# Gated attention loop: the next pair's decays ahead of this pair's scores, VectorE's extra work in other gaps, three deviation buffers

## The chip, the core and the metric

The kernel runs on one core of a Trainium2 chip. A core has a matrix engine (TensorE, PE in the rows), three engines for elementwise work (VectorE or DVE, ScalarE or ACT, GpSimd or POOL) and DMA queues. Each engine works through its own list of instructions in order; between engines there are only semaphores, so an instruction that waits holds up everything behind it on its engine. TensorE writes to PSUM, which is eight banks of 128 x 512 words. The metric is the device time of one execution in microseconds. Before the change it is 798.95 us (median of 3 runs, 793.87 to 803.24).

## The reference, cut to what matters

Six layers follow one another on x of shape (8, 256, 256): linear attention, cross attention, a low-rank feed-forward, causal linear attention, gated attention, and a mixture of 14 experts. The change touches the fifth. For each of 8 batches and 8 heads (head size 32):

```
log_D[s,t] = log_f_cum[s] - log_f_cum[t] + ig[t]     (t <= s, else -inf)
D  = exp(log_D - max_t log_D)
C  = (q k^T / sqrt(32)) * D
normalizer = max(|sum_t C|, exp(-max_log_D))
h  = (C / (normalizer + 1e-6)) v
h_norm = (h - mean(h)) / sqrt(var(h) + 1e-5) * norm_w   (mean, var over the 32 of a head)
x  = x + h_norm
```

Since the normalised h does not depend on a common factor, except through the 1e-5, the kernel never divides by the normalizer: it subtracts the mean by way of centred values, and adds 1e-5 times the squared normalizer to the variance.

## The kernel before, in words

`gated_attention` first makes the gates for all batches, and then runs the loop that is changed. The loop goes over 8 batches, and in a batch over 4 pairs of heads. `over_batches` writes the loop out flat: for each engine it has a list of phases with a lag, and in step s a phase with lag k works on batch s - k. The lists set the order on each engine; nothing reorders them later.

For one pair of heads:

- TensorE, `attend(pair)`: `scores` makes k q^T of the pair in `b_qk` (line 1846: for each head a matmul of 32 rows by 256 columns, and one of 128 columns for the second half of the keys). `b_qk` is one buffer, so `scores` waits (`s_ct`) until VectorE has used the scores of the pair before. `decays` (line 1832, two matmuls of 32 rows by 384 columns) and `mask` (line 1838, two bf16 matmuls of the full array) make the exponents of the *following* pair in one of two buffers `b_d`. The heads of a pair and of the following pair lie in different quarters of the 128 rows.
- ScalarE, `attend(pair)`: four exponentials (line 1944) turn the exponents of the following pair into `dt`.
- VectorE, `decayed(pair)`: two scalar_tensor_tensor (line 2024, one for each head) multiply scores by `dt` into `ct`. Below they are called the products.
- TensorE, `values` (line 1860, 16 matmuls for 4 heads, twice in a batch) multiplies `ct` by the values; ScalarE copies the result (`copy_o`, line 1950); TensorE turns it over (`turn_o`, line 1870); ScalarE copies that into the deviations `d` (`deviations`, line 1955).

The normalisation of a batch follows on VectorE and GpSimd, in steps between the products: `last_dimension` (lines 2036 to 2043: the normalizer, the last component, and the squared normalizer), `squares` on ScalarE (line 1961), `variance` (lines 2048, 2051), the power -0.5 on GpSimd (`deviation`, line 2107), `finish` (line 2059, d times that power), the weight on GpSimd (`weigh`, line 2112), and `add` to x (line 2064). VectorE's list before has, after the products of pair 0, 1, 2 and 3: `finish` of the batch with lag 3, `last_dimension` (lag 2), `add` (lag 3), `variance` (lag 2). The deviations have two buffers.

At the end of the loop the first two batches of the next stage's LayerNorm are done ahead (`norm_ahead`): VectorE's statistics (lines 233 to 240) behind `variance` of batch 6, GpSimd's power (line 271) just ahead of `deviation` of batch 7, and VectorE's normalisation (line 252) at `before_last`, just ahead of the phase with the greatest lag for batch 7. The next stage starts when all engines have ended this one.

Of the kernel before, what the change touches and what calls it, by code (L numbers as in the profile page):

```python
# [18 lines left out]
ALU = mybir.AluOpType  # L19
ACT = mybir.ActivationFunctionType  # L20
AX = mybir.AxisListType

P = 128
# [1684 lines left out]
def gated_attention(c, x, w):  # L1708
# [24 lines left out]
    v32 = c.take([P, TT, H, HD])  # L1733
    oT = c.take([P, QUADS, S])
    norm, scaled, squared, ssq, var, rr = [c.take([P, NT * H]) for _ in range(6)]
    d = c.take([P, 2, NT, H, HD])
    sq = c.take([P, NT * H, HD])
    ln.shift = c.take([P, 2, NT])

# [19 lines left out]
    def tensor(pe):  # L1759
# [75 lines left out]
        def mask(b, pair):  # L1835
            for j in range(2):
                diagonal = b_d[pair % 2][j][:, :].rearrange("p (a b) -> p a b", b=P)[:, 0:3:2, :]
                pe.matmul(diagonal, ident_bf[:, :], c.masked[:, :, :], start=False, stop=True,  # L1838
                          skip_group_check=True).then_inc(s_d, 1)

        def scores(b, pair, t, j):
            h = 2 * pair + j
            if t == 0 and j == 0:
                wait(pe, s_ct, b * H + 2 * pair)
            k, q = columns(b, h, t * P, (t + 1) * P)
            ins = pe.matmul(b_qk[j][:, t * S:t * S + S - t * P], k, q, start=True, stop=True)  # L1846
            if t == 1:
                ins.then_inc(s_qk, 1)
# [24 lines left out]
        def attend(pair):  # L1873
            def phase(b, par):
                following = None if isinstance(b, int) and b == NB - 1 and pair == PAIRS - 1 else \
                    (b + (pair + 1) // PAIRS, (pair + 1) % PAIRS)
                for j in range(2):
                    scores(b, pair, 0, j)
                if following:
                    for j in range(2):  # L1880
                        decays(*following, j)
                for j in range(2):
                    scores(b, pair, 1, j)
                if following:
                    mask(*following)
            return phase

        pe.wait_ge(s_v32, 6)
# [9 lines left out]
    def scalar(act):  # L1898
        wait_weights(act, w, "ga")

        normalise = ln.scalar(act, x, s_xT)

        def copy_x(i):
            act.wait_ge(s_xT, i + 1)
            b = IN_PAIRS[i]
            act.activation(xnT[:, :, b * S:(b + 1) * S], b_turn[i % 2][:, :].rearrange("p (n s) -> p n s", n=NC),
                           ACT.Copy).then_inc(s_xnT, 1)

        for i in range(2):
            normalise(i, i % 2)  # L1910
        for i in range(NB):
            copy_x(i)
            if i + 2 < NB:
                normalise(i + 2, i % 2)

        def take_values(b):
            act.wait_ge(s_v, b + 1)
            act.activation(v32[:, b * NT:(b + 1) * NT, :, 0:HD - 1],
                           b_v[b % 4][:, :].rearrange("p (t h d) -> p t h d", t=NT, h=H)[:, :, :, 0:HD - 1],
                           ACT.Copy).then_inc(s_v32, 1)  # L1920

        act.wait_ge(s_gb, 3)
        act.activation(e[G:P, :], neg[G:P, :], ACT.Exp).then_inc(s_act, 1)
        act.wait_ge(s_act, 1)
        act.activation(lsig[G:P, :], e[G:P, :], ACT.Ln, bias=1.0).then_inc(s_act, 1)
        act.wait_ge(s_sel, 1)
        for b in range(4):
            take_values(b)
        act.wait_ge(s_m, 1)
        act.activation(en[:, :], fm[:, :], ACT.Exp, scale=-1.0).then_inc(s_act, 1)  # L1930
        for b in range(4, 6):
            take_values(b)
        act.wait_ge(s_gT, 1)

        def decays(b, pair):
            for j in range(2):
                h = 2 * pair + j
                act.wait_ge(s_d, b * H + h + 1)
                wait(act, s_ct, b * H + h + 1 - DT_RING)
                bank, row = b_d[pair % 2][j], b * H + h  # L1940
                slot = dt[:, h % DT_RING, :]
                for k, cols in enumerate((slice(0, S), slice(S, 3 * P))):
                    bias = gT[:, k, row:row + 1] if isinstance(b, int) else gT[:, k, bass.ds(row, 1)]
                    ins = act.activation(slot[:, cols], bank[:, cols], ACT.Exp, bias=bias)  # L1944
                ins.then_inc(s_dt, 1)

        def copy_o(b, par):
            act.wait_ge(s_pv, b * QUADS + QUADS)
            wait(act, s_on, b)
            act.activation(oT[:, :, :], b_o[:, :].rearrange("p (n s) -> p n s", n=QUADS), ACT.Copy).then_inc(s_oT, 1)  # L1950

        def deviations(b, par):
            act.wait_ge(s_on, b + 1)
            wait(act, s_add, b - 1)
            act.activation(d[:, par].rearrange("p t h d -> p (t h d)"), b_on[:, :], ACT.Copy).then_inc(s_dev, 1)

        def squares(b, par):
            act.wait_ge(s_dev, b + 1)
            act.wait_ge(s_last, b + 1)
            wait(act, s_ssq, b)  # L1960
            act.activation(sq[:, :, :], d[:, par].rearrange("p t h d -> p (t h) d"), ACT.Square).then_inc(s_sq, 1)

        def attend(pair):
            def phase(b, par):
                if not (isinstance(b, int) and b == NB - 1 and pair == PAIRS - 1):
                    decays(b + (pair + 1) // PAIRS, (pair + 1) % PAIRS)
            return phase

        decays(0, 0)
        for b in range(6, NB):  # L1970
            take_values(b)
        over_batches(act, [(1, attend(0)), (2, copy_o), (1, attend(1)), (2, deviations), (1, attend(2)), (2, squares),
                           (1, attend(3))], depth=NB)

    def vector(dve):
        wait_weights(dve, w, "ga")
# [54 lines left out]
        def last_dimension(b, par):  # L2031
            n_ch.start(b)
            rows = slice(b * H, (b + 1) * H) if isinstance(b, int) else bass.ds(b * H, H)
            dve.wait_ge(s_dev, b + 1)
            total = d[:, par, :, :, HD - 1]
            n_ch.mark(dve.scalar_tensor_tensor(out=by_t(norm), in0=total, scalar=-1.0, in1=enT[:, :, rows], op0=ALU.mult,
                                               op1=ALU.max))
            dve.wait_ge(s_nch, n_ch.base + 1)
            n_ch.link(dve.tensor_tensor(by_t(norm), total, by_t(norm), ALU.max))
            dve.tensor_reduce(d[:, par, :, :, HD - 1], d[:, par, :, :, 0:HD - 1], AX.X, ALU.add,  # L2040
                              negate=True).then_inc(s_last, 1)
            n_ch.link(dve.tensor_scalar(scaled, norm, EPS, LN_EPS ** 0.5, ALU.add, ALU.mult))
            n_ch.link(dve.tensor_tensor(squared, scaled, scaled, ALU.mult))
            n_ch.end()

        def variance(b, par):
            dve.wait_ge(s_sq, b + 1)
            dve.tensor_reduce(ssq, sq[:, :, :], AX.X, ALU.add).then_inc(s_ssq, 1)
            dve.wait_ge(s_ssq, b + 1)
            wait(dve, s_rr, b)  # L2050
            dve.scalar_tensor_tensor(out=var, in0=ssq, scalar=1.0 / HD, in1=squared, op0=ALU.mult,  # L2051
                                     op1=ALU.add).then_inc(s_var, 1)
            if isinstance(b, int) and b == NB - 2:
                norm_ahead(c, dve, x, (s_add, AHEAD), parts=(0,))()

        def finish(b, par):
            dve.wait_ge(s_rr, b + 1)
            y = d[:, par].rearrange("p t h d -> p (t h) d")
            dve.tensor_tensor(y, y, rr.unsqueeze(2).broadcast_to([P, NT * H, HD]), ALU.mult).then_inc(s_y, 1)

        def add(b, par):
            dve.wait_ge(s_z, b + 1)
            xb = batch_of(x, b)
            dve.tensor_tensor(xb, xb, d[:, par].rearrange("p t h d -> p t (h d)"), ALU.add).then_inc(s_add, 1)

        over_batches(dve, [(1, decayed(0)), (3, finish), (1, decayed(1)), (2, last_dimension), (1, decayed(2)), (3, add),
                           (1, decayed(3)), (2, variance)], depth=NB,
                     before_last=norm_ahead(c, dve, x, (s_add, AHEAD), parts=(1,)))

    def gpsimd(pool):  # L2070
# [37 lines left out]

        def weigh(b, par):
            pool.wait_ge(s_y, b + 1)  # L2110
            z = d[:, par].rearrange("p t h d -> p t (h d)")
            pool.tensor_tensor(z, z, w.norm_w[:, :].unsqueeze(1).broadcast_to([P, NT, D]), ALU.mult).then_inc(s_z, 1)

        over_batches(pool, [(0, deviation), (0, weigh)], depth=NB, before_last=norm_ahead(c, pool, x))
# [534 lines left out]
```

## Time and profile before

| what | value |
|---|---|
| median of 3 runs | 798.95 us |
| profiled execution | 796.77 us, its span 794.9 us |
| loop, from the first scores to the last products | 443.06 to 521.34 us |
| end of the stage, from the last products to the last `add` | 521.34 to 535.30 us |
| busy over the span | PE 81%, VectorE 61%, ScalarE 44%, GpSimd 36% |

A profile's row of the timeline reads: start, duration, engine, line of the kernel, operation, tiles written and read, shape, count; in brackets the engine's idle time just before and what ended it. Rows of one line that follow one another are merged, with their count. PEld is the loading of a matmul's weights. A matmul in f32 shows as two records, so 8 records of line 1846 are the four score matmuls of a pair.

### The profile page before, as it was taken

The page shows a single profiled execution, that of the slowest core. Times are in us where ns is not written, and L with a number is a line of the kernel's source. Part 1 is how long each engine was busy: PE and PEld are TensorE (multiplying, and loading weights), DVE is VectorE, ACT ScalarE, POOL GpSimd, SP SyncE. Part 2 cuts the span into 40 slices and gives each one's busy share as a digit, 9 for nine tenths or more (in the row PEclk, how much of TensorE's full clock was granted, in tenths as well). Part 3 has the DMA queues.
Part 4 walks back from the last instruction along what each step waited for, and adds up shares of the span by engine and source line. Part 5 has one row for each costly group of instructions (what it writes and reads, how often), then busy time and mean ns, then how long its engine had stood idle before and what let it go on. Part 6 is the DMA issues. An engine that isn't in the chain of part 4 may idle for free.

```text
span 794.9 us, 16239 instructions
## 1 busy us (share of the span) xinstructions
PE 641.9 (81%) x4845; PEld 502.1 (63%) x4846; DVE 486.9 (61%) x1632; ACT 349.5 (44%) x874; POOL 285.0 (36%) x371
## 2 busy tenths in 40 slices
PE   4878996799999997997878766729179999999950
PEld 2556675467777764666655544419169999999940
DVE  3668883777777754546774477773853545555526
ACT  1333344156666665663237666625004443443320
POOL 4471212222333324221123043353023555555535
PEclk9898998699999999999999999965559999999985
DMA  8500008766666302400100000009901212212227
GB/s 277 116 1 2 0 0 113 86 84 82 83 81 82 45 4 82 185 1 16 25 14 1 2 2 1 2 0 330 347 21 48 68 60 64 64 57 66 59 59 264
DMA packets 52637, 57.43 MB, mean 72 GB/s; under 512 B 10105, under 2 KB 46398, under 8 KB 52448
## 3 DMA queue, kind: packets, MB, share of 16 engines
q1 hardware_dynamic: 45312, 44.28, 25.0%
q0 software_dynamic: 5088, 10.30, 4.4%
q10 hardware_dynamic: 2176, 2.10, 0.8%
q8 instruction: 30, 0.49, 0.3%
q14 instruction: 31, 0.25, 0.1%
HBM read 34.44 MB, written 10.09 MB: 56 GB/s over the span
## 4 chain that ended last, share of the span: by engine, by line
PE 49%; DVE 14%; issue 8%; POOL 4%; DMA 3%; ACT 3%; POOLq 1%; DVEq 0%; SPq 0%; ACTq 0%
PE bank L2310 10%; PE bank L2320 10%; POOL work L2107 3%; PE bank L1846 2%; DVE work L2024 2%; PE bank L1453 2%; PE bank L2288 2%; PE bank L353 2%; PE bank L2265 2%; PE bank L1004 2%; PE bank L972 2%; PE bank L1077 2%; PE bank L1463 1%; DMA work<-work 1%; PE bank L1056 1%
## 5 line engine op out<-in xcount | busy, mean ns | idle before, releaser
L2367 ACT ACTIVATE work<-bank,early 128x128 f32<-128x128 f32 x180 | 51.5, 369 | 94.6 <-PE bank L2310 94.5
L2310 PE MATMUL bank<-early 128*128 128x128 f32 x720 | 89.3, 278 | 0.0
L2310 PEld LDWEIGHTS bank<-early 128*128 128x128 f32 x720 | 85.6, 195 | 0.1
L2320 PE MATMUL bank<-work 128*128 x360 | 85.1, 380 | 0.7 <-ACT work L2367 0.7
L2531 POOL DMA_INDIRECT results<-work x45 | 50.5, 1122 | 63.4 <-DVE work L2495 63.4
L1166 ACT ACTIVATE work<-bank 128x384 f32<-128x384 f32 x128 | 59.6, 490 | 26.7 <-PE bank L1061 26.0
L2320 PEld LDWEIGHTS bank<-work 128*128 128x128 f32 x360 | 65.0, 190 | 8.0 <-issue 0.9
L2522 POOL DMA_INDIRECT early<-normalised,work x45 | 44.8, 995 | 59.7 <-DVE work L2476 40.0
L1264 DVE CUSTOM_DVE_ANT_0 work<-bank,causal 128x128 f32<-128x128 f32 x128 | 36.5, 285 | 33.3 <-PE bank L1045 31.7
L1944 ACT ACTIVATE work<-bank,work 128x256 f32<-128x256 f32 (+1 forms) x128 | 43.4, 422 | 25.8 <-PE bank L1838 25.8
L1266 DVE CUSTOM_DVE_ANT_0 work<-bank,causal 128x256 f32<-128x256 f32 x128 | 53.7, 420 | 0.2 <-issue 0.2
L353 PE MATMUL bank<-ident,work 128*128 128x128 f32 x224 | 36.6, 289 | 18.4 <-DVE work L252 7.2
L271 POOL TENSOR_TENSOR work<-work,minus_half 128x2 f32<-128x2 f32 x26 | 18.3, 707 | 90.4 <-DVE work L240 90.4
L2482 DVE COPY early<-work 128x1024 f32 x45 | 31.2, 694 | 31.0 <-PE bank L2310 19.4
L1846 PE MATMUL bank<-work,early 32*128 32x256 f32 (+1 forms) x256 | 29.5, 347 | 23.3 <-DVE work L2024 22.4
L2107 POOL TENSOR_TENSOR work<-work,minus_half 128x16 f32<-128x16 f32 x8 | 23.3, 2918 | 67.2 <-DVE work L2051 67.2
L2490 DVE TENSOR_TENSOR early<-bank,early 128x256 f32<-128x256 f32 x45 | 19.1, 425 | 45.6 <-PE bank L2320 45.6
L353 PEld LDWEIGHTS bank<-ident,work 128*128 128x128 f32 x224 | 26.2, 146 | 26.5 <-issue 19.4
L1846 PEld LDWEIGHTS bank<-work,early 32*128 32x128 f32 x256 | 21.9, 184 | 32.9 <-DVE work L2024 30.9
L2024 DVE SCALAR_TENSOR_TENSOR work<-bank,work 128x384 f32<-128x384 f32 x64 | 32.7, 552 | 15.5 <-PE bank L1846 15.2
L233 DVE BATCH_NORM_STATS2 work<-x 128x6 f32<-128x256 f32 (+1 forms) x96 | 35.7, 414 | 9.2 <-DMA x<-in_x 5.6
L1328 POOL TENSOR_TENSOR work<-work 128x512 bf16<-128x512 f32 x16 | 18.6, 1161 | 51.4 <-ACT work L1137 51.4
(325 smaller groups left out, 1614.8 us busy)
## 6 DMA issues: line engine op xcount, KB each, us to landing
work<-work SPq DMA_DIRECT2D x96, 128.0 KB, 4.8
work<-in_L_ffn_w SPq DMA_DIRECT2D x2, 3584.0 KB, 30.7
work<-in_L_ffn_w SPq DMA_DIRECT2D x1, 5120.0 KB, 17.1
work<-results SPq DMA_DIRECT2D x16, 256.0 KB, 6.0
early<-in_ctx_T SPq DMA_DIRECT2D x2, 1024.0 KB, 11.0
work<-in_L_ffn_w SPq DMA_DIRECT2D x1, 2048.0 KB, 11.0
normalised<-early ACTq DMA_DIRECT2D x8, 256.0 KB, 7.4
out<-x SPq DMA_DIRECT2D x8, 256.0 KB, 2.2
```

What stands on the lines that cost most here:

```text
L353: ins = pe.transpose(bank[:, c * S + t * P:c * S + (t + 1) * P], src[:, t, c * P:(c + 1) * P], ident[:, :])
L1166: act.activation(pt[:, n % PT_RING, :], b_st[i % 2][:, 0:3 * P], ACT.Exp, scale=SCALE).then_inc(s_exp, 1)
L1266: dve.tensor_tensor_reduce(out=junk[:, i % 2, P:3 * P], in0=bank[:, P:3 * P], in1=c.causal[:, P:3 * P], scale=1.0, scalar=NEG, op0=ALU.mul ...
L1846: ins = pe.matmul(b_qk[j][:, t * S:t * S + S - t * P], k, q, start=True, stop=True)
L1944: ins = act.activation(slot[:, cols], bank[:, cols], ACT.Exp, bias=bias)
L2024: dve.scalar_tensor_tensor(out=ct[:, h % CT_RING, :], in0=b_qk[j][:, 0:3 * P], scalar=SCALE, in1=dt[:, h % DT_RING, :], op0=ALU.mult, op1= ...
L2107: pool.tensor_tensor(rr, var, c.minus_half[:, 0:NT * H], ALU.pow).then_inc(s_rr, 1)
L2310: ins = pe.matmul(b_h[par][:, f * P:(f + 1) * P], b_.w1s[:, par, n, f * P:(f + 1) * P], b_.xsT[:, par, n, :], start=(n == 0), stop=(n == N ...
L2320: ins = pe.matmul(b_o[par][:, 0:D], b_.hT[:, par, f, :], w2[:, bass.ds(e, 1), f, :].rearrange("p a d -> p (a d)"), start=(f == 0), stop=(f ...
L2367: ins = act.activation(b_.hT[:, par, f, :], banks[2 + par][:, f * P:(f + 1) * P], ACT.Gelu, bias=b_.b1T[:, bass.ds(e, 1), f])
L2522: pool.indirect_dma_start(b_.rows[:, j % ROWS_RING, :], None, xd, bass.IndirectOffsetOnAxis(ap=b_.token[:, j:j + 1], axis=0)).then_inc(s_r ...
L2531: pool.indirect_dma_start(ys, bass.IndirectOffsetOnAxis(ap=b_.dest[:, j:j + 1], axis=0), b_.res[:, j % 2], None, bounds_check=2 * N_TOK - ...
```

## The change

On TensorE `decays` and `mask` of the following pair now stand ahead of `scores` of this pair, and the four score matmuls stand together. On VectorE the gaps behind the products of pair 0, 1, 2 and 3 now hold `variance` (lag 3), `add` (lag 4), `last_dimension` (lag 2) without its last two operations, and these two (`norm_squared`, lag 2) with `finish` (lag 3). The deviations get a third buffer. On ScalarE `squares` moves behind the exponentials of the last pair. VectorE's statistics ahead for the next stage stand behind `variance` of batch 7 instead of batch 6.

```diff
-    d = c.take([P, 2, NT, H, HD])
+    D_RING = 3
+    d = c.take([P, D_RING, NT, H, HD])
...
             def phase(b, par):
                 following = None if isinstance(b, int) and b == NB - 1 and pair == PAIRS - 1 else \
                     (b + (pair + 1) // PAIRS, (pair + 1) % PAIRS)
-                for j in range(2):
-                    scores(b, pair, 0, j)
                 if following:
                     for j in range(2):
                         decays(*following, j)
-                for j in range(2):
-                    scores(b, pair, 1, j)
-                if following:
                     mask(*following)
+                for t in range(NT):
+                    for j in range(2):
+                        scores(b, pair, t, j)
             return phase
...
         def deviations(b, par):
             act.wait_ge(s_on, b + 1)
-            wait(act, s_add, b - 1)
-            act.activation(d[:, par].rearrange("p t h d -> p (t h d)"), b_on[:, :], ACT.Copy).then_inc(s_dev, 1)
+            wait(act, s_add, b + 1 - D_RING)
+            act.activation(d[:, b % D_RING].rearrange("p t h d -> p (t h d)"), b_on[:, :], ACT.Copy).then_inc(s_dev, 1)
...
-        over_batches(act, [(1, attend(0)), (2, copy_o), (1, attend(1)), (2, deviations), (1, attend(2)), (2, squares),
-                           (1, attend(3))], depth=NB)
+        over_batches(act, [(1, attend(0)), (2, copy_o), (1, attend(1)), (2, deviations), (1, attend(2)), (1, attend(3)),
+                           (2, squares)], depth=NB)
...
-            dve.tensor_reduce(d[:, par, :, :, HD - 1], d[:, par, :, :, 0:HD - 1], AX.X, ALU.add,
+            dve.tensor_reduce(d[:, b % D_RING, :, :, HD - 1], d[:, b % D_RING, :, :, 0:HD - 1], AX.X, ALU.add,
                               negate=True).then_inc(s_last, 1)
+
+        def norm_squared(b, par):
             n_ch.link(dve.tensor_scalar(scaled, norm, EPS, LN_EPS ** 0.5, ALU.add, ALU.mult))
             n_ch.link(dve.tensor_tensor(squared, scaled, scaled, ALU.mult))
             n_ch.end()
...
-            if isinstance(b, int) and b == NB - 2:
+            if isinstance(b, int) and b == NB - 1:
                 norm_ahead(c, dve, x, (s_add, AHEAD), parts=(0,))()
...
-        over_batches(dve, [(1, decayed(0)), (3, finish), (1, decayed(1)), (2, last_dimension), (1, decayed(2)), (3, add),
-                           (1, decayed(3)), (2, variance)], depth=NB,
+        over_batches(dve, [(1, decayed(0)), (3, variance), (1, decayed(1)), (4, add), (1, decayed(2)), (2, last_dimension),
+                           (1, decayed(3)), (2, norm_squared), (3, finish)], depth=NB,
                      before_last=norm_ahead(c, dve, x, (s_add, AHEAD), parts=(1,)))
```

The first place is TensorE in the middle of the loop, from the turning over of one batch to the products' values of the next pairs. Before, with line 1846 the scores, 1832 the decays, 1838 the mask, 1860 the values, 1870 the turning over:

```order
L1870 MATMUL bank<-ident,work 128x128 x4
L1846 MATMUL bank<-work,early 128x256 x2
L1832 MATMUL bank<-work 128x384 x2
L1846 MATMUL bank<-work,early 128x128 x2
L1838 MATMUL bank<-masked,ident_bf 128x2x128 x2
L1860 MATMUL bank<-work 32x256 x4
L1860 MATMUL bank<-work 32x128 x4
L1846 MATMUL bank<-work,early 128x256 x2
L1832 MATMUL bank<-work 128x384 x2
L1846 MATMUL bank<-work,early 128x128 x2
L1838 MATMUL bank<-masked,ident_bf 128x2x128 x2
```

After the change the lines are one further down: 1847 the scores, 1833 the decays, 1839 the mask, 1861 the values, 1871 the turning over.

```order
L1871 MATMUL bank<-ident,work 128x128 x4
L1833 MATMUL bank<-work 128x384 x2
L1839 MATMUL bank<-masked,ident_bf 128x2x128 x2
L1847 MATMUL bank<-work,early 128x256 x2
L1847 MATMUL bank<-work,early 128x128 x2
L1861 MATMUL bank<-work 32x256 x4
L1861 MATMUL bank<-work 32x128 x4
L1833 MATMUL bank<-work 128x384 x2
L1839 MATMUL bank<-masked,ident_bf 128x2x128 x2
L1847 MATMUL bank<-work,early 128x256 x2
L1847 MATMUL bank<-work,early 128x128 x2
```

The decays no longer stand between the two halves of the scores; decays and mask stand between the values (or the turning over) and the scores, so scores that VectorE waits for have both ahead of them.

The second place is VectorE's end of the stage. Before, from `variance` of batch 6 (its line 2051) to `finish` of batch 6 (line 2059) and `last_dimension` of batch 7, with the statistics ahead (lines 233 to 240) between them:

```order
L2051 SCALAR_TENSOR_TENSOR work<-work 128x16
L233 BN_STATS work<-x 128x6 x2
L237 BN_AGGR work<-work 128x2 x2
L240 TENSOR_SCALAR work<-work 128x2
L233 BN_STATS work<-x 128x6 x2
L237 BN_AGGR work<-work 128x2 x2
L240 TENSOR_SCALAR work<-work 128x2
L2059 TENSOR_TENSOR work<-work 128x512
L2036 SCALAR_TENSOR_TENSOR work<-work 128x16
```

After the change, from `variance` of batch 7 (lines 2049 and 2052) to the last `add` (line 2065; the one above is that of batch 6, and line 2060 is `finish` of batch 7):

```order
L2049 TENSOR_REDUCE work<-work 128x16
L2052 SCALAR_TENSOR_TENSOR work<-work 128x16
L233 BN_STATS work<-x 128x6 x2
L237 BN_AGGR work<-work 128x2 x2
L240 TENSOR_SCALAR work<-work 128x2
L233 BN_STATS work<-x 128x6 x2
L237 BN_AGGR work<-work 128x2 x2
L240 TENSOR_SCALAR work<-work 128x2
L2065 TENSOR_TENSOR x<-x,work 128x512
L2060 TENSOR_TENSOR work<-work 128x512
L252 TENSOR_SCALAR work<-x,work 128x256 x4
L2065 TENSOR_TENSOR x<-x,work 128x512
```

The statistics moved behind the last variance, and the normalisation ahead (line 252) between the last `finish` and the last `add`. GpSimd's list has the same order before and after. Its end, from `weigh` of batch 6 to `weigh` of batch 7 by the lines of the changed kernel:

```order
L2113 TENSOR_TENSOR work<-work,early 128x512
L271 TENSOR_TENSOR work<-work,minus_half 128x2 x2
L2108 TENSOR_TENSOR work<-work,minus_half 128x16
L2113 TENSOR_TENSOR work<-work,early 128x512
```

The two powers of the next stage (line 271), which wait for VectorE's statistics, stand ahead of the power of batch 7 (line 2108, before the change line 2107).

## Rows read from the trace of the kernel before

**Rows 1.** Chain of waits, starts of batches 0 to 2, then batch 3: start us, us, what.
```profile
443.06 0.48 PE bank L1846 x2
...
451.39 0.49 PE bank L1846 x2
...
461.08 0.48 PE bank L1846 x2
...
472.04 2.92 POOL work L2107
```

**Rows 2.** Timeline, VectorE's and GpSimd's steps of batch 3, and turning over (columns above).
```profile
474.14 0.39 PE L1838 MATMUL bank<-masked,ident_bf 128*128 128x256 bf16 x2
...
474.37 0.60 PE L1870 MATMUL bank<-ident,work 128*128 128x128 f32 x4
...
474.98 0.69 DVE L2059 TENSOR_TENSOR work<-work 128x512 f32<-128x512 f32 x1 [1.75 <-POOL work L2107]
...
475.75 1.09 POOL L2112 TENSOR_TENSOR work<-work,early 128x512 f32<-128x512 f32 x1 [0.80 <-DVE work L2059]
```

**Rows 3.** Timeline, the first pair of batch 3 and the start of the next pair.
```profile
471.21 0.48 PE L1846 MATMUL bank<-work,early 32*128 32x256 f32 x2 [0.81 <-DVE work L2024]
...
471.23 0.59 PE L1832 MATMUL bank<-work 32*128 32x384 f32 x2
...
472.07 0.39 PE L1838 MATMUL bank<-masked,ident_bf 128*128 128x256 bf16 x2
472.20 1.02 DVE L2024 SCALAR_TENSOR_TENSOR work<-bank,work 128x384 f32<-128x384 f32 x2 [0.24 <-PE bank L1846]
...
472.39 1.36 ACT L1944 ACTIVATE work<-bank,work 128x256 f32<-128x256 f32 x4 [0.71 <-PE bank L1838]
472.40 0.86 PE L1860 MATMUL bank<-work 128*32 128x256 f32 x16
...
473.28 0.48 PE L1846 MATMUL bank<-work,early 32*128 32x256 f32 x2
```

**Rows 4.** Timeline before the loop: decays alone, and the mask behind them.
```profile
439.37 0.91 PE L1832 MATMUL bank<-work 32*128 32x384 f32 x4 [0.63 <-DVE work L2013]
440.21 0.11 PEld L1838 LDWEIGHTS bank<-masked,ident_bf 128*128 128x128 bf16 x2 [0.55 <-issue]
```

**Rows 5.** Timeline, the last pair of all: scores alone, products, first half of `variance`.
```profile
519.37 0.92 PE L1846 MATMUL bank<-work,early 32*128 32x256 f32 x8 [0.49 <-DVE work L2024]
520.32 1.02 DVE L2024 SCALAR_TENSOR_TENSOR work<-bank,work 128x384 f32<-128x384 f32 x2 [0.41 <-PE bank L1846]
521.26 0.68 DVE L2048 TENSOR_REDUCE work<-work 128x16 f32<-128x512 f32 x1
```

**Rows 6.** Stretches: batch 3, next stage to its experts. us, PE PEld DVE ACT POOL busy, PEclk.
```profile
471.20:481.25 10.05, 7.02 (x92) 4.51 (x92) 7.44 (x18) 6.93 (x20) 3.99 (x2) 1.00 0.01 2
...
535.30:595.00 59.70, 36.97 (x180) 35.68 (x181) 34.56 (x110) 12.17 (x23) 11.27 (x25) 0.50 0.67 230
```

**Rows 7.** Timeline, VectorE and GpSimd at the end of the stage.
```profile
522.06 0.74 DVE L233 BATCH_NORM_STATS2 work<-x 128x6 f32<-128x256 f32 x2
...
524.40 0.17 DVE L240 TENSOR_SCALAR work<-work 128x2 f32<-128x2 f32 x1
...
525.98 1.07 DVE L2039 TENSOR_TENSOR work<-work 128x16 f32<-128x16 f32 x1
526.98 1.36 POOL L271 TENSOR_TENSOR work<-work,minus_half 128x2 f32<-128x2 f32 x2
...
529.52 1.38 DVE L252 TENSOR_SCALAR work<-x,work 128x256 f32<-128x256 f32 x4
529.68 3.00 POOL L2107 TENSOR_TENSOR work<-work,minus_half 128x16 f32<-128x16 f32 x1 [1.34 <-DVE work L2051]
```

**Rows 8.** Timeline of an earlier stage: line 252 beside a tensor_tensor of GpSimd.
```profile
315.17 1.29 POOL L1528 TENSOR_TENSOR x<-x,early 128x256 f32 x2
315.24 1.37 DVE L252 TENSOR_SCALAR work<-x,work 128x256 f32<-128x256 f32 x2 [0.81 <-POOL work L271]
```

More of the change, by code:

```diff
@@ L1960, in squares @@
             wait(act, s_ssq, b)
-            act.activation(sq[:, :, :], d[:, par].rearrange("p t h d -> p (t h) d"), ACT.Square).then_inc(s_sq, 1)
+            act.activation(sq[:, :, :], d[:, b % D_RING].rearrange("p t h d -> p (t h) d"), ACT.Square).then_inc(s_sq, 1)
         def attend(pair):
@@ L2034, in last_dimension @@
             dve.wait_ge(s_dev, b + 1)
-            total = d[:, par, :, :, HD - 1]
+            total = d[:, b % D_RING, :, :, HD - 1]
             n_ch.mark(dve.scalar_tensor_tensor(out=by_t(norm), in0=total, scalar=-1.0, in1=enT[:, :, rows], op0=ALU.mult,
@@ L2057, in finish @@
             dve.wait_ge(s_rr, b + 1)
-            y = d[:, par].rearrange("p t h d -> p (t h) d")
+            y = d[:, b % D_RING].rearrange("p t h d -> p (t h) d")
             dve.tensor_tensor(y, y, rr.unsqueeze(2).broadcast_to([P, NT * H, HD]), ALU.mult).then_inc(s_y, 1)
@@ L2063, in add @@
             xb = batch_of(x, b)
-            dve.tensor_tensor(xb, xb, d[:, par].rearrange("p t h d -> p t (h d)"), ALU.add).then_inc(s_add, 1)
-        over_batches(dve, [(1, decayed(0)), (3, finish), (1, decayed(1)), (2, last_dimension), (1, decayed(2)), (3, add),
-                           (1, decayed(3)), (2, variance)], depth=NB,
+            dve.tensor_tensor(xb, xb, d[:, b % D_RING].rearrange("p t h d -> p t (h d)"), ALU.add).then_inc(s_add, 1)
+        over_batches(dve, [(1, decayed(0)), (3, variance), (1, decayed(1)), (4, add), (1, decayed(2)), (2, last_dimension),
+                           (1, decayed(3)), (2, norm_squared), (3, finish)], depth=NB,
                      before_last=norm_ahead(c, dve, x, (s_add, AHEAD), parts=(1,)))
@@ L2110, in weigh @@
             pool.wait_ge(s_y, b + 1)
-            z = d[:, par].rearrange("p t h d -> p t (h d)")
+            z = d[:, b % D_RING].rearrange("p t h d -> p t (h d)")
             pool.tensor_tensor(z, z, w.norm_w[:, :].unsqueeze(1).broadcast_to([P, NT, D]), ALU.mult).then_inc(s_z, 1)
```

## The prediction

> **What bounds the kernel now.** The change lies in one stage, so I read that stage. The chain of waits comes first [rows 1]. It gives the starts of batches 0, 1 and 2 at 443.06, 451.39 and 461.08, that is 8.33 us for batch 0 and 9.69 for batch 1; the timeline puts the start of batch 3 at 471.21 [rows 3], so batch 2 takes 10.13. From there a batch takes 10.05 [rows 6]. In every full batch the chain passes through GpSimd's power, 2.92 us [rows 1]. The timeline shows why [rows 2]: `finish` stands behind the first pair's products in VectorE's list, one pair after `variance`, and VectorE sits idle 1.75 us for the power. TensorE waits behind that: it needs the products before it may write new scores.
>
> The timeline of a single pair is the second view [rows 3]. Scores start at 471.21, decays at 471.23: the four matmuls of 32 rows run side by side. The mask starts at 472.07, the values at 472.40, and the products at 472.20, 0.99 after the scores. They end at 473.22, and the next scores start 0.06 later. A pair without further waits thus takes 2.07 us, and four of them 8.28, against 10.05. This 1.8 us a batch is what the change can reach for on VectorE.
>
> The stretches are the third view [rows 6]: in a batch VectorE is busy 7.44 us, TensorE 7.02, ScalarE 6.93. No engine looks full. But TensorE's 7.02 holds only while decays run beside scores.
>
> **TensorE's new order.** I cost it by blocks, each from its start to the start of what follows.
> - Scores alone, as in the last pair [rows 5]: products start 0.95 after them (instead of 0.99). Their records span 0.92.
> - Decays alone: 439.37 to the mask at 440.21, so 0.84 [rows 4].
> - Mask: 472.07 to the values at 472.40, so 0.33 [rows 3].
> - Where the shape of the matmuls changes, the next block starts shortly ahead of the modelled end of the one before: decays end at 440.28 and the mask starts at 440.21 [rows 4]; the mask ends at 472.46 and the values start at 472.40 [rows 3]. That is 0.07 and 0.06 early. Taking 0.07 for switches that no row shows, scores count 0.92 - 0.07 = 0.85, values 0.86 - 0.07 = 0.79 [rows 3], turning over 0.60 - 0.07 = 0.53 [rows 2].
>
> Decays of the following pair use the same quarters of the rows as the scores just issued, and the full-array mask stands between them and the next scores, so nothing in this order runs side by side. From one pair's scores to the next TensorE needs 0.85 + 0.84 + 0.33 = 2.02 with nothing between, 2.81 with values (twice in a batch), 2.55 with turning over (once). VectorE's path is 0.95 + 1.02 + 0.06 = 2.03. The larger one counts each time: 2.03 + 2.81 + 2.55 + 2.81 = **10.20 us a batch**. The wait for the power goes, and TensorE is late next: scores that VectorE has released stand behind values, decays and mask.
>
> The other engines fit. VectorE's gaps are the pair periods less 1.02: 1.79, 1.53, 1.79 and 1.01. Its other work is 7.44 less four times 1.02, 3.4 us in all, and the tightest gap holds `finish` at 0.69 [rows 2] and two operations on 16 columns. Four exponentials take 1.36 from just after the mask [rows 3], and must be done 2.8 us or more later. The power of 2.92 now has three pairs. The third buffer lets `add` come a batch later and ScalarE's copy wait for an `add` already done; its cost is nothing, covered by that batch of distance.
>
> **The loop's sum.** Start: TensorE waits for the values until 443.06; the decays and mask of pair 1 now stand ahead of the first scores, +0.84 + 0.33 = +1.17. Batch 0 has one group of values and no turning over: 3 x 2.03 + 2.81 = 8.90. Batches 1 to 6: 6 x 10.20 = 61.20. Batch 7 has no decays at its end: 2.81 + 2.55 + 2.03, then 0.95 + 1.02 to the end of the products, 9.36. Together 80.63, against 521.34 - 443.06 = 78.28 before: **+2.35 us**. The early batches lose, since they never waited for the power; the full ones gain nothing.
>
> **The stage's end.** Call the end of the last products T; before, the stage ends at T + 13.96. GpSimd's order is unchanged: `weigh` of batch 5 and 6, the two powers of the next stage, the power of batch 7. Those two need VectorE's statistics, which now stand behind `variance` of batch 7.
> - `norm_squared`, two small operations, and `finish` of batch 5, 0.69, take about 1.05, and `weigh` runs T + 1.15 to 2.25 (1.09, 0.08 after `finish` [rows 2]).
> - `variance` of batch 6 is held at its second operation until `weigh` ends: beside `weigh`, a small VectorE operation on two SBUF inputs took 1.07 [rows 7]. The power then runs T + 2.4 to 5.3, `finish` of batch 6 to 6.05, `weigh` 6.1 to 7.2, and `variance` of batch 7 ends at 7.25.
> - The statistics take 522.06 to 524.57, 2.5 us [rows 7]: T + 9.75. The second power of the next stage, 0.68: 10.45. The power of batch 7, 3.0 [rows 7]: 13.4; before, it ended at 532.68, T + 11.34.
> - `finish` to 14.1, `weigh` 14.2 to 15.3. The normalisation ahead, 1.38 for four operations [rows 7], formerly lay beside the power; now it stands between `finish` and `add`. Two such operations beside GpSimd's tensor_tensor took 1.37, twice their usual, and ended just after it [rows 8], so three of the four run after `weigh`: 16.35. `add`, as long as `finish`, 0.69: T + 17.0, or **+3.05 us**.
>
> If neither hold happens, the same steps give T + 15.75, +1.8. If the powers of the next stage cost no wait, the power of batch 7 starts where `variance` ends, and the end falls about where it was, 0. These are the bounds of the term; I take +3.05, since both holds have a row.
>
> **Total.** The profiled execution took 796.77, its span 794.9, the rest outside it is unchanged. 796.77 + 2.35 + 3.05 = 802.2; I say **802**. The median of the runs shown, 798.95, is 2.2 above the profiled one; their spread of 9.4 is wider than the effect. What a measurement here tells from no change is about 1%, 8 us.
>
> **Rivals.**
> - *Switches cost less.* The turning over starts 0.23 after a mask [rows 2], not 0.33: without a change of shape 0.10 is saved. If the three unmeasured switches of a late pair were so cheap, it would take 2.51 or 2.25, a batch 2.03 + 2.51 + 2.25 + 2.51 = 9.30, and the loop would lose 6 x 0.90, and 0.3, 0.5 and 0.2 in batch 0, batch 7 and the start: 6.4 us. 802.2 - 6.4 = 795.8, or 794.5 with the low bound of the end. Against it, both measured switches of shape cost the 0.10. Chance 0.15.
> - *VectorE bounds the loop.* The 7.02 us of TensorE in 10.05 [rows 6] speak for it: if most of the new decays hid beside other matmuls, each pair would take 2.03, a batch 8.12. Then 6 x 2.08, 0.8 in batch 0 and 1.3 in batch 7 go: 802.2 - 14.6 = 787.6. Against it, decays and scores of one quarter of the rows cannot overlap, and the mask takes the whole array. Chance 0.07.
> - *A full drain at every switch; slower.* If a block started only at the end of the one before, the place is TensorE's three unmeasured switches in each late pair (scores to values or turning over, that to decays, mask to scores), the price 0.07 each: +0.21 for late pairs and, through the two switches of a pair with nothing between, 2.16 instead of 2.03. A batch becomes 10.96, the loop 6 x 0.76 + 0.6 + 0.5 + 0.1 = 5.8 longer: **808**. It passes 1% from about 0.03 a switch on. Against it, both switches with a row started before the end. Chance 0.13. The Trainium skill, "TensorEngine Tiling (Array Packing)", Key Properties, says that changing the tiling mode drains TensorE. By a complete drain the sum would be this rival's 808; the two measured switches agree that it costs, with a start 0.06 to 0.07 ahead of the modelled end.
> - *The end does not grow*, since the statistics find time earlier: 802.2 - 3.05 = 799.2. Chance 0.08.
> - *The change does not do what it says*: excluded by the order of the built program, which shows both moves.
> - My forecast: 0.57.
>
> The clock could add a little to any of these. In the loop it is 1.00, 2.4 GHz [rows 6]; from the end of the stage to the experts it is 0.50, 1.2 GHz, TensorE having gone idle [rows 6]. TensorE goes idle after the last batch in both orders, so I count nothing.
>
> **Numbers.** Slower than 808 or so is reached by the drain and by the upper end of my own sum with the spread of the runs: slower 0.17. Faster by over 1% needs the second rival: 0.07, and 0.01 of the first. The rest, 0.75, is within 1%. The range goes from the first rival's 794.5 to the drain's 808: 794 to 808; outside lie the second rival and the far end of the third.
>
> **What would show it.** In the profile after: TensorE's idle time ahead of the scores nearly gone in pairs 1 to 3, with values, decays, mask and scores end to end, and 2.8 us from scores to scores there; a batch at 10.2 us, batch 0 at 8.9; the first scores 1.17 later; `finish` never waiting for the power inside the loop. At the end, GpSimd's two powers of the next stage between `weigh` of batch 6 and the last power, waiting for VectorE, and line 252 stretched beside the last `weigh`; 17 us from the last products to the last `add`. I would be wrong if scores start within 2.1 us of one another where values lie between, or if the products start much later than 0.95 after their scores.

## The result and the profile after

The changed kernel takes 804.0 us (median of 20 runs), against 796.8 us for the kernel before in the same comparison. The ratio is 1.0071, with a 95% interval of 1.0051 to 1.0092; two of the 20 runs after, at 865 us, were in a slow state of the chip and are left out of it. That is about 5.7 us longer (4.1 to 7.3), under the 1% that I called no change, and clearly not a gain. The forecast was a sum of +5.4 us.

The profiled execution after has a span of 797.3 us, only 2.4 above that of before, although the changed stage is 6.3 us longer: the loop starts at 438.92 here and at 443.06 before, and these 4.1 us were gained in stages that the change does not touch. So the stage is compared by its own length. In the table the loop counts from the first scores before, and from the first decays after.

| stretch | before | forecast | after |
|---|---|---|---|
| loop, from the first decays or scores to the last products | 78.28 | 80.63 | 81.04 |
| a full batch | 10.05 | 10.20 | 10.25 |
| end of the stage, to the last `add` | 13.96 | 17.0 | 17.51 |

The chain of waits of the profile after, in batch 3 (start, duration, what), to be compared with [rows 1] and [rows 3]. Lines of the kernel are one further down: 1847 the scores, 1861 the values, 1833 the decays, 1839 the mask, 1871 the turning over, 2023 the products.

```profile
468.94 0.56 DVE work L2023
...
469.54 0.92 PE bank L1847 x8
470.46 0.79 PE bank L1861 x16
471.25 0.84 PE bank L1833 x4
472.09 0.32 PE bank L1839 x2
472.42 0.85 PE bank L1847 x8
473.27 0.59 PE bank L1871 x4
473.86 0.84 PE bank L1833 x4
474.70 0.33 PE bank L1839 x2
475.02 0.85 PE bank L1847 x8
...
477.83 0.90 PE bank L1847 x8
...
479.79 0.48 PE bank L1847
```

GpSimd's power is gone from the chain, and TensorE stands there end to end: scores, values, decays, mask, scores. The blocks are the ones of the sum: 0.85, 0.79, 0.84, 0.33; only the turning over takes 0.59 instead of 0.53. VectorE enters the chain once a batch, behind the last pair, where nothing stands between two scores. As a stretch the same batch reads as follows, to be compared with [rows 6] (us; busy time of PE, PEld, DVE, ACT, POOL; granted clock; share and GB/s of DMA):

```profile
469.54:479.79 10.25, 10.12 (x92) 5.55 (x93) 7.33 (x18) 7.09 (x20) 3.99 (x2) 1.00 0.01 2
```

TensorE went from 7.02 us busy to 10.12, with the same number of matmuls. VectorE's work is about as long as before, 7.33 against 7.44.

The end of the stage, by the timeline of VectorE and GpSimd after, to be compared with [rows 7]. Lines 2052 and 2060 are the second operation of `variance` and `finish`, 2065 `add`, 2108 the power, 2113 `weigh`, 271 the power of the next stage:

```profile
521.05 1.09 POOL L2113 TENSOR_TENSOR work<-work,early 128x512 f32<-128x512 f32 x1 [4.75 <-DVE work L2060]
521.61 0.57 DVE L2052 SCALAR_TENSOR_TENSOR work<-work 128x16 f32<-128x16 f32 x1
522.18 0.69 DVE L2065 TENSOR_TENSOR x<-x,work 128x512 f32<-128x512 f32 x1
522.25 3.38 POOL L2108 TENSOR_TENSOR work<-work,minus_half 128x16 f32<-128x16 f32 x1
...
527.06 0.57 DVE L2052 SCALAR_TENSOR_TENSOR work<-work 128x16 f32<-128x16 f32 x1
...
529.88 0.17 DVE L240 TENSOR_SCALAR work<-work 128x2 f32<-128x2 f32 x1
529.96 0.68 DVE L2065 TENSOR_TENSOR x<-x,work 128x512 f32<-128x512 f32 x1
530.13 1.07 POOL L271 TENSOR_TENSOR work<-work,minus_half 128x2 f32<-128x2 f32 x1 [0.51 <-DVE work L240]
531.17 2.90 POOL L2108 TENSOR_TENSOR work<-work,minus_half 128x16 f32<-128x16 f32 x1
534.11 0.69 DVE L2060 TENSOR_TENSOR work<-work 128x512 f32<-128x512 f32 x1 [3.46 <-POOL work L2108]
534.72 2.15 DVE L252 TENSOR_SCALAR work<-x,work 128x256 f32<-128x256 f32 x4
534.88 1.20 POOL L2113 TENSOR_TENSOR work<-work,early 128x512 f32<-128x512 f32 x1 [0.81 <-DVE work L2060]
536.79 0.68 DVE L2065 TENSOR_TENSOR x<-x,work 128x512 f32<-128x512 f32 x1
```

The last power (line 2108) starts at 531.17, behind the second power of the next stage, which waited for VectorE's statistics until 530.13. The last `variance` had ended at 527.63. And line 252 takes 2.15 us beside `weigh` where it took 1.38 [rows 7]. The last products end at 519.96, so the stage ends 17.51 us later.

### The profile page after: what moved, and what is told of

Read it like the earlier page. It is cut to its first block, busy times and chain, and to the rows that moved or that the text cites. A ratio compares the mean times of both kernels' runs of the same rounds, so it can differ in the third digit from the quotient of the medians.

```text
span 797.3 us, 16238 instructions
## 1 busy us (share of the span) xinstructions
PE 661.6 (83%) x4845; PEld 508.1 (64%) x4846; DVE 486.9 (61%) x1632; ACT 350.8 (44%) x874; POOL 286.5 (36%) x371
## 4 chain that ended last, share of the span: by engine, by line
PE 53%; DVE 12%; issue 7%; DMA 3%; POOL 3%; ACT 2%; POOLq 0%; DVEq 0%; SPq 0%; ACTq 0%
PE bank L2311 10%; PE bank L2321 9%; PE bank L1847 3%; PE bank L1833 3%; PE bank L1453 2%; PE bank L2289 2%; PE bank L2266 2%; PE bank L1004 2%; PE bank L972 2%; PE bank L1077 1%; PE bank L1463 1%; PE bank L1861 1%; PE bank L353 1%; DMA work<-work 1%; PE bank L1056 1%
## 5 line engine op out<-in xcount | busy, mean ns | idle before, releaser
L252 DVE TENSOR_SCALAR work<-x,work 128x256 f32<-128x256 f32 (+1 forms) x52 | 28.5, 589 | 15.1 <-POOL work L271 14.9
L1056 PE MATMUL bank<-work 99*128 99x256 bf16 x128 | 35.2, 275 | 1.3 <-ACT work L1166 0.6
```

What stands on the lines that cost most here:

```text
L1056: pe.matmul(bank[:, 0:S], k6[0:top, ring, g, 0:P], q6[0:top, ring, g, :], start=True, stop=False, skip_group_check=True)
```

## The experiments

Theory: the loop lost because decays and scores no longer run side by side, so TensorE's blocks add up and bound it; VectorE's new list by itself is a gain of about 12 us that TensorE hides. The end lost because the next stage's statistics, and so GpSimd's powers, came onto the path. Main rivals: VectorE's list, or the longer lags, caused both.

**TensorE's order of before, the rest as changed.**

```diff
+                for j in range(2):
+                    scores(b, pair, 0, j)
                 if following:
                     for j in range(2):
                         decays(*following, j)
+                for j in range(2):
+                    scores(b, pair, 1, j)
+                if following:
                     mask(*following)
-                for t in range(NT):
-                    for j in range(2):
-                        scores(b, pair, t, j)
```

> The changed kernel with TensorE's order of before (scores, decays, scores, mask); VectorE's new gaps and the three buffers stay. My theory, that the new TensorE order makes decays and scores run one after the other and so makes TensorE the bound: without it every pair takes the 2.07 us of an undisturbed pair before, a batch 8.3 us, the loop 66 to 67 us instead of 81.0 (78.3 before); the end of the stage stays at 17.5 us. 12 less in the loop and 3.5 more at the end make about 788, ratio 0.989. The rival, that VectorE's work bounds the loop whatever TensorE's order: the loop stays above 78 us and the time at 800 or more.

Measured: ratio 0.9886 (0.9845 to 0.9927), median 790.73. The loop takes 68.67 us, the end 17.51. The loop is about 2 us above what was expected, and batch 0 holds that; the columns are those of the stretch above, for batches 0 and 3:

```profile
443.96:454.75 10.79, 8.50 (x73) 5.04 (x73) 4.09 (x8) 4.96 (x15) 0.00 (x0) 0.68 0.01 2
...
471.34:479.62 8.28, 7.03 (x94) 4.52 (x94) 7.35 (x18) 6.93 (x20) 3.99 (x2) 1.00 0.01 2
```

In batch 0 of this execution the granted clock was 0.68 on the mean, so in part 1.2 GHz. In the execution before, batch 0 takes 8.33 us [rows 1] at a clock of 1.00, with the same work of TensorE ahead of the loop; why the clock fell here is open. A full batch takes 8.28, as forecast for VectorE's new list. So VectorE's list is the gain that the change could have had, and TensorE's order takes it all away.

**TensorE's new order alone.** The lines of TensorE's `phase` in the diff of the change, put into the kernel before. It ran twice, the second time for its rows, since in the first profile the granted clock was 0.51 in the loop (447.10 to 587.30).

> The kernel before with TensorE's new order alone. My theory: late pairs of 2.81 and 2.60 us come together with the wait for the power, which stays; a batch takes 10.2 in the early batches and 10.4 from batch 2 on, the loop about 82 us against 78.3; the end of the stage stays at 14.0. About 4 more, ratio 1.005. The rival, that the loop's loss in the changed kernel came from VectorE's list: the loop stays at 78 us, ratio 1.000.

> The kernel before with TensorE's new order alone, run again for its rows. My theory as before: batches of 10.2 to 10.4 us from batch 1 on, loop about 82 us from the first decays, end of the stage 14.0 us. The rival: loop 78 us.

Measured: ratio 1.0036 (1.0008 to 1.0064), median 798.97; the second run 798.05 against 798.16 of one run before. The loop takes 81.82 us, the end 13.97. A batch (stretch of batch 3, then VectorE in it):

```profile
472.42:482.70 10.28, 10.14 (x92) 5.55 (x93) 7.43 (x18) 7.14 (x20) 4.00 (x2) 1.00 0.01 2
```
```profile
476.19 0.69 DVE L2057 TENSOR_TENSOR work<-work 128x512 f32<-128x512 f32 x1 [1.79 <-POOL work L2105]
```

TensorE's order alone reproduces the loop of the changed kernel, with VectorE still waiting 1.79 us for the power in each full batch. At 81.82 against 81.04 VectorE's whole new list is worth 0.8 us behind this TensorE. The loop came out as the theory has it, and the ratio of 1.005 that was expected lies within the interval.

**Decays ahead, the mask behind the scores.** One call moved in the changed kernel:

```diff
                 if following:
                     for j in range(2):
                         decays(*following, j)
-                    mask(*following)
                 for t in range(NT):
                     for j in range(2):
                         scores(b, pair, t, j)
+                if following:
+                    mask(*following)
```

> The changed kernel with decays still ahead of this pair's scores, but the mask behind the scores. My theory: what cost time was the full-array mask and the change of shape between decays and scores; with decays and scores next to each other, in different quarters of the rows, they run side by side again, pairs take 2.03 to 2.1 us, the loop 65 to 67 us, ratio 0.988. The rival, that decays cost their 0.84 us wherever they stand ahead of scores that VectorE waits for: late pairs stay at 2.6 to 2.8 us and the loop at 80 us or more.

Measured: ratio 0.9883 (0.9848 to 0.9918), median 787.1. The loop takes 65.13 us, and a pair in it 2.03. TensorE's timeline, from one pair to the next, with values between them, and VectorE's products beside it:

```profile
465.35 0.92 PE L1847 MATMUL bank<-work,early 32*128 32x256 f32 x8
466.20 0.39 PE L1839 MATMUL bank<-masked,ident_bf 128*128 128x256 bf16 x2
466.52 0.86 PE L1861 MATMUL bank<-work 128*32 128x256 f32 x16
467.31 0.59 PE L1833 MATMUL bank<-work 32*128 32x384 f32 x2
467.38 0.48 PE L1847 MATMUL bank<-work,early 32*128 32x256 f32 x2
```
```profile
466.30 1.02 DVE L2024 SCALAR_TENSOR_TENSOR work<-bank,work 128x384 f32<-128x384 f32 x2
```

Decays start at 467.31, scores 0.07 later, as soon as VectorE's products (467.32) allow: the two run side by side again, and values and mask fit into the wait. In the one pair of a batch with neither values nor turning over behind it, the decays run alone, from 464.50 to the scores at 465.35, which just fits. The rival, that decays ahead of the scores cost their own time, falls. What cost time was the full-array mask between the two.

**VectorE's old list with this order.** Decays, the scores together, then the mask, as in the run ahead, in the kernel before.

> The kernel before with decays ahead, scores together and the mask behind them: TensorE's better order, and VectorE's old list. My theory: the wait for GpSimd's power bounds the full batches, and TensorE's order gives only the 0.04 us between 0.99 and 0.95 in the pairs that are not held by it; loop 77.5 to 78 us, the end of the stage 14.0. The rival, that the gain with the mask behind came from TensorE's order itself: loop 70 us or less.

Measured: loop 77.89 us, end 13.96, one run of 794.12 (a single run, so the stage is compared and not the time). VectorE waits for the power as before:

```profile
472.57 0.69 DVE L2058 TENSOR_TENSOR work<-work 128x512 f32<-128x512 f32 x1 [1.79 <-POOL work L2106]
```

TensorE's better order gives 0.4 us without VectorE's list. Both are needed: with the old list the power bounds the batch, with the mask ahead TensorE does.

**GpSimd's powers of the next stage behind the last power.** In the changed kernel:

```diff
         def weigh(b, par):
+            if isinstance(b, int) and b == NB - 1:
+                norm_ahead(c, pool, x)()
             pool.wait_ge(s_y, b + 1)
...
-        over_batches(pool, [(0, deviation), (0, weigh)], depth=NB, before_last=norm_ahead(c, pool, x))
+        over_batches(pool, [(0, deviation), (0, weigh)], depth=NB)
```

> The changed kernel, but GpSimd's two powers of the next stage stand behind the power of batch 7 instead of ahead of it. My theory of the end: the power of batch 7 then starts right behind its variance, 3.5 us earlier; the two powers take 0.6 of that back from the last weigh; the end of the stage falls from 17.5 us to 14.6, the loop stays at 81.0, ratio 1.0035 against before. The rival, that the end is longer because of the longer lags alone: it stays at 17 us.

Measured: ratio 1.0019 (0.9993 to 1.0045), median 798.53; loop 81.04, end 14.17. GpSimd's rows:

```profile
530.24 1.09 POOL L2115 TENSOR_TENSOR work<-work,early 128x512 f32<-128x512 f32 x1 [0.88 <-DVE work L2060]
531.43 2.90 POOL L2108 TENSOR_TENSOR work<-work,minus_half 128x16 f32<-128x16 f32 x1
534.29 1.36 POOL L271 TENSOR_TENSOR work<-work,minus_half 128x2 f32<-128x2 f32 x2
535.62 1.16 POOL L2115 TENSOR_TENSOR work<-work,early 128x512 f32<-128x512 f32 x1
```

The last power starts 0.10 after `weigh` of batch 6, 7.75 us after the last products instead of 11.2. The wait for the statistics is 3.3 of the 3.55 us that the end had lost, where 2.9 was expected. The lags by themselves did not delay the last power: before, it starts 8.34 after the last products (521.34 to 529.68 [rows 7]).

**The normalisation ahead of the last `finish`.** In the changed kernel VectorE's call at `before_last` moves into `finish` (shown is where it goes):

```diff
         def finish(b, par):
+            if isinstance(b, int) and b == NB - 1:
+                norm_ahead(c, dve, x, (s_add, AHEAD), parts=(1,))()
             dve.wait_ge(s_rr, b + 1)
```

> The changed kernel with the normalisation ahead in front of the last finish instead of the last add. My theory: beside the power of batch 7 it takes 1.4 us, off the path, and the add starts right behind the last weigh; the end of the stage falls from 17.5 to 16.8 us, the loop stays. The rival, that the hold beside the last weigh costs nothing because the add waits for weigh anyway: 17.5 us.

Measured: end 16.72, loop 81.04, one run of 798.5.

```profile
531.13 1.54 DVE L252 TENSOR_SCALAR work<-x,work 128x256 f32<-128x256 f32 x4
534.67 0.69 DVE L2062 TENSOR_TENSOR work<-work 128x512 f32<-128x512 f32 x1 [2.00 <-POOL work L2109]
536.56 0.69 DVE L2067 TENSOR_TENSOR x<-x,work 128x512 f32<-128x512 f32 x1 [1.20 <-POOL work L2114]
```

Line 252 now lies beside the power and off the path, and the last `add` waits for `weigh` alone: 0.8 us of the end was the hold beside `weigh`. With the 3.3 of the run ahead that makes 4.1, more than the 3.55 lost: without the wait for the statistics the last power starts 0.6 earlier than before.

**Both repairs together**: the mask behind the scores, GpSimd's powers behind the last power.

> The mask behind the scores, and GpSimd's two powers of the next stage behind the power of batch 7, both in the changed kernel. The two effects lie one after the other, so they should add: a loop of 65.1 us and an end of 14.2 us, together 79.3 against 92.2 before, 13 us less, ratio 0.984. If instead the next stage only waits longer for something else, the stage gets shorter and the time does not follow: ratio 0.988 or more.

Measured: ratio 0.9791 (0.9754 to 0.9828), median 782.41 against 798.62. Loop 65.14, end 14.17, together 79.31 against 92.24 before. A batch:

```profile
466.40:474.51 8.11, 8.11 (x94) 5.16 (x92) 7.32 (x18) 6.92 (x20) 3.99 (x2) 1.00 0.01 2
```

The stage's 12.9 us are the ones expected. The ratio is lower than the 0.984 expected, which lies outside its interval: the interval is 13.7 to 19.6 us, so it holds at least 0.8 us, and in its middle a few, that the stage does not explain. In the two profiles 1.2 us lies ahead of the loop, which starts at 441.87 here and at 443.06 before; where the rest comes from is open. This version is faster than the kernel before, and so than the changed one.

**Two deviation buffers instead of three**, in the same kernel (`D_RING = 2`).

> The same kernel as with both, with two deviation buffers instead of three. My theory: the third buffer costs and gives nothing; ScalarE's copy of a batch comes about when the add two batches earlier ends, so it waits under 0.1 us; loop 65.1 to 65.5. The rival, that the later add needs the third buffer: the copy waits for the add, the last-dimension step behind it comes late, and the loop takes 67 us or more.

Measured: loop 65.14, end 14.18, one run of 783.05. ScalarE's rows with three buffers (the run ahead) and with two, where line 1944 are the exponentials and 1955 the copy into the deviations:

```profile
469.60 1.36 ACT L1944 ACTIVATE work<-bank,work 128x256 f32<-128x256 f32 x4 [0.18 <-PE bank L1839]
470.83 0.62 ACT L1955 ACTIVATE work<-bank 128x512 f32<-128x512 f32 x1
```
```profile
471.31 1.36 ACT L1944 ACTIVATE work<-bank,work 128x256 f32<-128x256 f32 x4 [0.18 <-PE bank L1839]
472.80 0.60 ACT L1955 ACTIVATE work<-bank 128x512 f32<-128x512 f32 x1
473.34 1.36 ACT L1944 ACTIVATE work<-bank,work 128x256 f32<-128x256 f32 x4
```

With two buffers the copy waits for an `add` that ends at 472.70. It starts 1.49 us after its exponentials instead of 1.23, so it waits 0.26, more than the 0.1 expected; only the 0.18 us of slack ahead of the next exponentials is used up, and they start 2.03 after the last ones in both. So in this kernel the third buffer neither costs nor gives anything; in the changed kernel, with the mask ahead, it was not tried.

## Why the prediction was right, step by step

- *What bounds before, and what the change removes.* Right. The wait for the power costs 1.8 us a batch: with VectorE's new list and TensorE's old order a batch takes 8.28 against 10.05.
- *TensorE's blocks.* Right where they bound the loop: each block in the chain after is that of the sum, and pairs with values between take 2.81, as summed. Two were mis-sized. The turning over was forecast at 0.53 and takes 0.59, which is most of 10.25 against 10.20 a batch and of 81.04 against 80.63. Before, it stood behind the mask, of the same shape, and its weights were being loaded (474.29) ahead of its first matmul (474.37 [rows 2]) while the mask still ran; behind the scores both start at 473.20. That is the likely reason, and no run isolates it. The other is a pair with nothing between, where the forecast gave TensorE 2.02. The first pairs after show less:

```profile
440.09 0.92 PE L1847 MATMUL bank<-work,early 32*128 32x256 f32 x8
440.85 0.81 PE L1833 MATMUL bank<-work 32*128 32x384 f32 x4
441.59 0.39 PE L1839 MATMUL bank<-masked,ident_bf 128*128 128x256 bf16 x2
442.17 0.92 PE L1847 MATMUL bank<-work,early 32*128 32x256 f32 x8 [0.19 <-DVE work L2023]
```

  Scores and decays take 0.76 and 0.74 there instead of 0.85 and 0.84, and TensorE then sits idle for VectorE. The forecast's "nothing in this order runs side by side" is thus 0.2 us too strict between scores and decays. It did no harm, by luck: VectorE's 2.03 bounds that pair anyway.
- *Switches of shape.* The forecast took 0.07 us ahead of the modelled end for all, from two measured switches. After the change, scores to values, values to decays and mask to scores show the same. Scores to decays, without a change of shape, start 0.16 ahead (440.85 against an end at 441.01), so a change of shape costs about 0.09. The rival of cheap switches and the rival of a complete drain both fall. The Trainium skill, "TensorEngine Tiling (Array Packing)", Key Properties, says that a change of tiling mode drains TensorE. The rows agree in that such a change costs; no block waited for the whole modelled end of the one before.
- *VectorE as the bound.* It did not happen in the changed kernel, and it happens at once when the mask moves: 2.03 a pair, 65.1 us. The decays can hide beside the scores, as that rival had it, but only without the mask between.
- *The end.* Right in its mechanism, 3.55 instead of 3.05 us. Held as forecast: the second operation of `variance` (0.57) and line 252 (2.15). Not forecast were two holds the other way, on GpSimd: the power of batch 6 took 3.38 instead of 2.90, and the second power of the next stage 1.07 instead of 0.68. Together that is 0.87; the term is only 0.5 short because the other steps together were forecast about 0.4 too long.
- *ScalarE, the third buffer, the start.* Nothing was lost on ScalarE. The third buffer was costed at nothing, and in the repaired kernel the loop is as long with two. The first scores start 1.17 us after the first decays (438.92 to 440.09), exactly the term.

The sum was 0.9 us short of the stage's 6.3. The measured ratio's interval holds both. The absolute 802 against 804.0 owes something to luck: the sum started from one profiled execution at 796.77, where the three runs known then had a median of 798.95, and the later median of before came out at 796.8.

## What to carry to other kernels

Before work is put ahead of a wait to fill it, look at what it ran beside: here two groups of 32-row matmuls shared TensorE, and a full-array mask between them made the engine go from 7.0 to 10.1 us a batch with not one matmul more. Sum the blocks of every engine under the new order, not its busy time under the old one. And when lags grow, follow what is tied to the last batch, since a step that was hidden there (the next stage's statistics) can come to stand ahead of the last chain on another engine.

## What was not expected of the hardware

At the end of the stage GpSimd and VectorE hold each other in both directions. In the rows of the end after, the second operation of `variance` takes 0.57 us where it starts within `weigh` (521.61, with `weigh` from 521.05 to 522.14), and 0.17 alone (472.14). The power of 128x16 takes 3.38 us where VectorE's `add` of 0.69 starts 0.07 ahead of it, and 2.90 at 531.17. In the loop after, an `add` that starts within the running power costs neither anything: the power at 513.40 takes 2.90 and the `add` at 515.24 takes 0.68.

```profile
513.40 2.90 POOL L2108 TENSOR_TENSOR work<-work,minus_half 128x16 f32<-128x16 f32 x1 [0.72 <-DVE work L2052]
```
```profile
515.24 0.68 DVE L2065 TENSOR_TENSOR x<-x,work 128x512 f32<-128x512 f32 x1
```

The difference of 0.48 is a good part of the `add`'s length, as if the power had waited with its reading; no run here tells that from another cause. The Trainium skill, "GPSIMD Engine Reference", Specifications, says that GpSimd's interfaces to SBUF are shared with VectorE, with contention from VectorE's instructions in a 2-port perf mode or with two SBUF inputs. The rows agree for `variance` within `weigh` and for the `add` at the start of the power; they show no cost for the `add` late within the power.
